# Next tile's gather moved to the head of GpSimd's turn, its indices held in an on-chip table; first expert weights ordered before the stores of x

## The edit

The slot indices of all routed tiles are loaded once, by one DMA of single 4-byte elements, into a table `tokens` (a column per tile). It is issued on the SyncE queue after the write of the table to DRAM and before the first routed expert's weights. The gather copies its column to `slot_idx` on GpSimd in place of the DMA of indices, and in the loop it stands first in the turn, ahead of the first broadcast; the very first gather (of tile 5) stays where it was and waits for the table. `row_is_shared` moves into `y`'s space to make room. At the start of the stage the three first loads of w1 are issued ahead of the three stores of x.

```diff
+                for c in EARLY:
+                    sp.dma_start(w1_in_rows[:, c, :], fc1_w[0, c * 128:(c + 1) * 128, :]).then_inc(w1_in[c], 16)
                 for lo, hi in APART:
                     sp.dma_start(total_rows[0:N, :].rearrange("(t p) d -> p t d", p=P)[lo:hi],
                                  x_rows[lo:hi]).then_inc(total_out, 16)
                 sp.dma_start(total_rows[N:N + S, :].rearrange("(p r) d -> p r d", r=2),
                              x_rows[0:S // 2, 0:2, :]).then_inc(total_out, 16)
-                for c in EARLY:
-                    sp.dma_start(w1_in_rows[:, c, :], fc1_w[0, c * 128:(c + 1) * 128, :]).then_inc(w1_in[c], 16)
...
                 sp.wait_ge(merged_out, 16)
+                with nc.allow_non_contiguous_dma(reason="a column per tile"):
+                    sp.dma_start(tokens[:], slot_token[SHARED * S:, :].rearrange("(j s) o -> s j o", s=S)[:, :, 0:1]
+                                 ).then_inc(tokens_in, 16)
...
                 def gather(j, again):
                     if again:
                         pool.wait_ge(x_turned, j - SHARED)
-                    nc.gpsimd.sem_inc(go, 1)
-                    nc.gpsimd.dma_start(slot_idx[:], slot_token[bass.ds(j * S, S), :]).then_inc(idx_in, 16)
-                    pool.wait_ge(idx_in, 16 * (j - SHARED + 1))
+                    nc.gpsimd.tensor_copy(slot_idx[:], tokens[:, bass.ds(j - SHARED, 1), :]
+                                          .rearrange("s o i -> s (o i)")).then_inc(idx_ok, 1)
+                    pool.wait_ge(idx_ok, j - SHARED + 1)
                     nc.gpsimd.sem_inc(go, 1)
                     nc.gpsimd.indirect_dma_start(xg[:], None, token_rows,
                                                  bass.IndirectOffsetOnAxis(ap=slot_idx[:, 0:1], axis=0)).then_inc(xg_in, 16)
...
                 def tile(j, before, again, add=True):
+                    if not isinstance(j, int):
+                        gather(j + 1, True)
                     spread_row(j, 0, again)
...
                     if isinstance(j, int) and j + 1 == SHARED:
                         pool.wait_ge(tables_ok, 1)
-                        pool.wait_ge(merged_out, 16)
+                        pool.wait_ge(tokens_in, 16)
                         pool.wait_ge(token_out, 48)
                     load_row(j + 1, 0, j + 1, True)
-                    if not isinstance(j, int) or j + 1 >= SHARED:
-                        gather(j + 1, not isinstance(j, int))
+                    if isinstance(j, int) and j + 1 == SHARED:
+                        gather(j + 1, False)
```

More of the change, by code:

```diff
@@ L1192, in mixture @@
         xfT = x_space[:, 0:KD * N].rearrange("p (k n) -> p k n", k=KD)
-        slot_idx = fb("slot_idx", [S, 2], I32)
+        slot_idx = fb("slot_idx", [S, 1], I32)
+        tokens = fb("tokens", [S, NTAB - SHARED, 1], I32)
         out_idx = fb("out_idx", [S, 2], I32)
@@ L1230, in mixture @@
         first_f = fb("first_f", [NTAB, S])
-        row_is_shared = fb("row_is_shared", [NTAB, S])
+        row_is_shared = y[0:NTAB, 4 * S:5 * S]
         shared_i = fb("shared_i", [SHARED, S, 2], I32)
@@ L1246, in mixture @@
         row_in = [sem(f"row_in{u}") for u in range(2)]
-        idx_in, xg_in, y_out, go = (sem(s) for s in ("idx_in", "xg_in", "y_out", "e_go"))
+        tokens_in, idx_ok, xg_in, y_out, go = (sem(s) for s in ("tokens_in", "idx_ok", "xg_in", "y_out", "e_go"))
         out_idx_in, y_ok = sem("out_idx_in"), sem("y_ok")
```

## What the kernel has to compute

```python
xf = x.reshape(T, D)                                   # 625 x 768, layer-normed rows
scores = xf @ gate_w + gate_b
scores = scores.at[:, :K_SHARED].set(NEG_INF)          # expert 0 is shared
topv, topi = jax.lax.top_k(softmax(scores), K_ROUTE)   # 3 of 16 experts
combine = zeros.at[arange(T)[:, None], topi].add(topv)
combine = combine.at[:, :K_SHARED].add(1.0)
h = jnp.einsum('td,edh->eth', xf, fc1_w) + fc1_b[:, None, :]   # 768 -> 1536
h = jax.nn.gelu(h, approximate=False)
h = (h - mu) * rsqrt(var + 1e-5) * ln_w[:, None, :] + ln_b[:, None, :]
y = jnp.einsum('eth,ehd->etd', h, fc2_w) + fc2_b[:, None, :]   # 1536 -> 768
return jnp.einsum('te,etd->td', combine, y)
```

## The kernel as it stood

| What | Value |
| --- | --- |
| time, median of three (lowest to highest) | 2220.52 us (2220.02 to 2222.54) |
| the profiled execution: its own time, span | 2237.94 us, 2236.4 us |
| PE busy, DVE, ACT, POOL | 1821.4 us (81%), 1350.6 (60%), 834.2 (37%), 885.6 (40%) |
| second product, line 1501, matmuls x1344 | 453.7 us, mean 496 ns |
| row broadcasts on POOL, line 1363, x112 | 212.4 us; idle before them 114.0 us, of it 62.1 for the ln_b row |
| queue q0 (issued by software) | 22144 packets, 21.97 MB, 5.2% of the span of 16 engines |
| queue q1 (weights among others) | 60994 packets, 202.40 MB, 27.4% |
| chain that ended last: gather of tokens, slot indices | 2% and 1% of the span |

### Profiler output for the unedited kernel

The page is one execution under the profiler, slowest core; times in us unless marked ns, Lnnn a source line. Parts: engine busy times, 40 slices in busy tenths (PEclk is TensorE's granted clock), DMA queues, the critical chain, the costliest instruction groups (busy, mean ns, idle before and its releaser), DMA issues. The chain is left out here.

```text
span 2236.4 us, 35616 instructions
## 1 busy us (share of the span) xinstructions
PE 1821.4 (81%) x8050; PEld 1320.0 (59%) x8051; DVE 1350.6 (60%) x1791; ACT 834.2 (37%) x1837; POOL 885.6 (40%) x887
## 2 busy tenths in 40 slices
PE   0469959999757598999965399999999988998895
PEld 0335547777546456777753276666676665666663
DVE  7976748888769334555543774556335657446542
ACT  0551047777544213333311232335223534324331
POOL 3790016656501103665641245334343333443431
PEclk9999979999978699999987689999999999999998
DMA  9400031111171302222112431476615588646654
GB/s 290 119 1 3 1 79 41 41 44 40 31 179 46 120 0 48 39 38 42 34 23 63 144 113 18 150 246 196 221 29 173 188 302 303 212 149 235 219 167 140
DMA packets 101911, 253.13 MB, mean 113 GB/s; under 512 B 33203, under 2 KB 33961, under 8 KB 101076
## 3 DMA queue, kind: packets, MB, share of 16 engines
q1 hardware_dynamic: 60994, 202.40, 27.4%
q10 hardware_dynamic: 18720, 28.09, 5.4%
q0 software_dynamic: 22144, 21.97, 5.2%
HBM read 221.55 MB, written 32.75 MB: 114 GB/s over the span
## 5 line engine op out<-in xcount | busy, mean ns | idle before, releaser
L1501 PE MATMUL psum<-w,work 128*128 128x384 f32 x1344 | 453.7, 496 | 0.0
L771 POOL DMA_INDIRECT logit_tab<-logit,idx x352 | 339.3, 964 | 260.0 <-issue 124.1
L1501 PEld LDWEIGHTS psum<-w,work 128*128 128x128 f32 x1344 | 259.5, 195 | 173.0 <-issue 11.0
L806 PE MATMUL psum<-fs_hi,pick 125*128 x704 | 250.9, 356 | 68.3 <-ACT pick L852 35.7
L1179 DVE TENSOR_TENSOR w_lo<-w_in_rows,w_hi 128x1536 fp32r<-128x1536 f32 x96 | 181.2, 1939 | 173.8 <-ACT w_hi L1176 163.7
L1363 POOL PARTITION_BROADCAST all_rows<-row x112 | 212.4, 1896 | 114.0 <-DMA row<-in_L_ffn_ln_b 62.1
L806 PE MATMUL psum<-fd_hi,pick 125*128 x704 | 256.1, 364 | 0.1
L904 DVE SCALAR_TENSOR_TENSOR relu<-psum,attn_s 128x768 f32<-128x768 f32 x176 | 161.7, 955 | 143.4 <-PE psum L806 127.0
L806 PE MATMUL psum<-fd_lo,pick 125*128 x704 | 239.8, 341 | 0.0
L806 PE MATMUL psum<-fs_lo,pick 125*128 x704 | 239.8, 341 | 0.0
L806 PEld LDWEIGHTS psum<-fs_hi,pick 125*128 125x128 f32 x704 | 133.7, 190 | 123.2 <-issue 105.3
(11 more groups left out here) (318 smaller groups left out, 2944.2 us busy)
## 6 DMA issues: line engine op xcount, KB each, us to landing
w_in_rows<-in_L_ffn_fc_w SPq DMA_DIRECT2D x96, 768.0 KB, 6.5
w<-in_L_ffn_fc_w SPq DMA_DIRECT2D x96, 768.0 KB, 6.1
rows<-row_tab ACTq DMA_DIRECT2D x92, 256.0 KB
logit_tab<-absent SPq DMA_DIRECT2D x5, 2187.5 KB
pair<-logit_tab SPq DMA_DIRECT2D x5, 2187.5 KB
logit_tab<-logit,idx POOLq DMA_INDIRECT x352
weights<-in_L_gnn_W1s SPq DMA_DIRECT2D x1, 2304.0 KB
weights<-in_L_gnn_W1d SPq DMA_DIRECT2D x1, 2304.0 KB
```

What stands on the lines that cost most here:

```text
L771: nc.gpsimd.indirect_dma_start(logit_tab[k], bass.IndirectOffsetOnAxis(ap=idx[:, u:u + 1], axis=0), logit[:, u, :], None).then_inc(scatter ...
L806: last = nc.tensor.matmul(psum[0:EB, to + lo:to + hi], pick[:, i, v, side * EB:(side + 1) * EB], parts[side][half][:, bass.ds(tiles[2 * (i ...
L1501: last = nc.tensor.matmul(bank[3 + b][:, 0:HALF], hT[:, c, :], w2[:, c, b * HALF:(b + 1) * HALF], start=(c == 0), stop=(c == KF - 1))
```

## Forecast, written ahead of the run

TensorE was taken to set the pace, stopping 30.6 us for gathered tokens. Gains of 22 us, less 4 for the table, plus 1 at the start, made 19 us: 2220.5 - 19 = 2201.5 us, range 2191 to 2214 us.

## Measured

New time over old: 1.0115, so slower.

The changed kernel takes 2248.27 us (median of four runs, 2243.0 to 2249.27) against 2220.27 us for the kernel before in the same comparison: a ratio of 1.0115 (95% interval 1.0094 to 1.0137), so it is 1.15% slower (28 us by the medians), where 19 us faster was forecast. The profiled execution took 2248.24 us.

A forecast was written before the change was run, and what follows sets the result against it.

The forecast's parts named there:

- the waits for tokens go: Routed tiles: with the gather ordered about a step ahead, TensorE's nine waits for gathered tokens, 30.6 us in all, should vanish.
- 22 us of the 30.6 are kept: Routed tiles: of 30.6 us of removed token waits, 22 us stay gained, as VectorE's split or small headroom limits some tiles.
- the table: Before the first routed expert: 3968 small packets take up to 20 us, delaying the weights queued behind; 4 us lost.
- the start: Start of the stage: first weights come earlier, but ScalarE then waits for the later stores; 1 us gained.
- The strongest way to the other side: Table packets delay weights 20 us, token waits become weight and VectorE waits; 10 us kept, about 2230 us; slower by over 0.2%: 0.06.

## Looking back

### Why the prediction was wrong

**The cause.** GpSimd's first row broadcast of each turn was put behind the early gather, and the gather waits until TensorE has transposed the tile before. So the broadcast starts just when VectorE makes the late split of the next expert's weights, and stretches it from 5.09 to 6.55 us; all 14 changes of expert show the long split now, 3 of 14 did before. That split is what TensorE's next first product waits for. Holding the broadcast in the otherwise unchanged kernel cost 0.71% (16 us). Letting it go first in the changed kernel, with the gather still early, won back 1.4% of the time (31 us) and put the kernel at 0.9975 of the time before. In the profiled executions this swap shortened the loop over routed tiles from 751.9 to 725.4 us: 19.5 us of it TensorE's idle time, 7.0 us its matmuls. The slow first slices of the product, 9.8 to 10.9 instead of about 8.7 us, come only in part from the longer wait: with the broadcast first they were still slow after 13 of the 14 changes, against 2 before the change.

**Step that held: the waits for tokens go.** They did: 30.6 us in nine tiles before, none after.

**Step that failed: "22 us of the 30.6 are kept".** With the broadcast out of the way, the early gather kept 2.2 us in the loop (727.6 to 725.4 us). All nine waits lay in tiles at whose end the expert changes, and there VectorE, not the gather, sets the next start. This is the timeline of one of them in the kernel before:

```profile
1753.53 1.54 PE L1462 MATMUL psum<-ident,work 128*128 128x128 f32 x6 [3.28 <-DMA work<-token_rows,slot_idx]
1754.35 5.08 DVE L1179 TENSOR_TENSOR w_lo<-w_in_rows,w_hi 128x1536 fp32r<-128x1536 f32 x3
...
1754.87 7.61 PE L1501 MATMUL psum<-w,work 128*128 128x384 f32 x16
...
1759.35 1.01 DVE L1686 TENSOR_TENSOR xgT_lo<-psum,xgT_hi 128x512 fp32r<-128x512 f32 x2
...
1762.02 1.15 PE L1477 MATMUL psum<-w_hi,xgT_hi 128*128 128x512 f32 x3
```

TensorE waited 3.28 us for tokens. Had it not, its next first product could still not have begun before VectorE finished at 1759.35 + 1.01 = 1760.36 us, having split without a pause: 1.66 us before it did. The nine tiles summed in this way (0, 1.6, 1.2, 1.0, 0, 0, 2.2, 1.8 and 0.3 us) give about 8 us that could be kept, not 22, by an estimate that takes VectorE's work as it lay. The prediction named this limit and quoted 13.4 us of such waits, but did not ask where in each tile VectorE's chain ended. The kernel with only the table and the new order of the first loads, the gather late, was 15 us faster than before (0.9931). In its profile 10.0 us of that lie in the loop, where 25 us of the waits for tokens went and all 14 late splits were short, and 5.0 us ahead of it, a stretch in which executions differ by as much (below). Of the 7.8 us between the early and the late gather in the loop, 6.7 us are TensorE's idle time (43.4 against 36.7 us); where they come from was not tested.

**Step that was missing: what else moves when the gather moves.** The diff puts the gather ahead of the first broadcast, on an engine that took its work in that order, so the gather's wait (11.33 us in one tile) became the broadcast's. The prediction followed the gather to its early place and said nothing of the broadcast behind it, so its sum has no term for it. The broadcast's reader on VectorE was not held up by it (in the changed kernel that operation waited for TensorE alone, 152.5 us); its neighbour was.

Over the 22 whole steps from the first routed tile on, the loop took 727.56 us before (1438.92 to 2166.48 us) and 751.94 us after (1424.90 to 2176.84 us), 24.4 us more: 2.2 us kept, less about 26.5 us that the held broadcast cost. TensorE's idle time within them rose from 44.0 to 63.0 us, that is 19.0 us of it; the remaining 5.4 us are slower matmuls. That last figure is small because the kernel before ran slowly elsewhere, after its waits for tokens: the 16 matmuls at 1754.87 us above took 7.61 us, where they take 5.3 at full rate. With 24 idle-time transposes added to the changed kernel, which leave VectorE's split as long, the time fell by 1.13% (25 us); they brought the first slices to full rate after 10 of the 14 changes. That is back at the time of the kernel before (1.0002), which had slow stretches of its own.

**Terms mis-sized: the table and the start.** The table of 3968 single elements was put at up to 20 us, with 4 us of loss to the weights behind it. It landed 3.9 us after its issue, and ScalarE, which makes the first part of each split, waited 1.2 us in all for the first routed expert's weights, against 1.3 us in the kernel before. A mean packet of another queue, carrying 1 KB, was the wrong measure for elements of 4 bytes on this one. The reordered first loads were counted as 1 us, and the runs do not settle their worth: from the mixture's start to the first product of the first routed tile it took 180.7 us before (1258.2 to 1438.9) and 179.9 us after (1245.0 to 1424.9), but 174.2 us in the kernel with the added transposes, which does the same up to there. The four kernels with the new order took 172.1 to 179.9 us, the two with the old one 180.7 and 184.1.

**The strongest way to the other side**, weights held back by the table's packets and the waits for tokens turning into waits for weights and VectorE, had half of it: the waits did turn into waits for VectorE, but not through the table. Its 2230 us lay nearer the 2248 us measured than the forecast did.

The Trainium skill bears on the stretched split and on the slow start. Its page "SBUF — State Buffer", section "Who interferes with whom", states that a VectorE instruction with two SBUF inputs contends with a GpSimd instruction that reads SBUF. The weight split has two SBUF inputs and the broadcast reads SBUF, and the trace agrees: 6.55 against 5.09 us. For VectorE's 2-port perf mode, of which it says that `tensor_tensor` has none, the page has whoever issues second blocked for the whole of the other's instruction. Here both grew, the split by 1.46 us and the broadcast from 1.79 to 2.39 us, and neither by the other's whole length. Its page "TensorE: Matmul & The Clock Gate", section "HAM oscillation — how this bites in real kernels", states that waits between batches of matmuls make the next batch start at the lower clock; the trace agrees in all 14 changes of the changed kernel, with granted clocks of 0.76 to 0.85 over the first slices after waits of 3.6 to 5.8 us, but not in every wait: after waits of about 2.1 us the kernel before had 0.83 in one tile (1571.65 us) and 1.00 in another (1695.71 us).

### What to carry to other kernels

A wait that a profile charges to one transfer is worth only the distance to the next thing that could have ended in its place: read, tile by tile, when the runner-up finished, before summing. When an instruction moves to the head of an in-order engine's turn, its wait is inherited by all that stands behind it, so ask for each of those not only who reads its result but which other engine will be working beside it at its new moment. Two calls that swapped places on an engine with 40% busy time were worth 1.4% of this kernel.

### What the runs showed of the hardware

- A row broadcast on GpSimd beside a three-slice fp32 split on VectorE cost the split 1.46 us (5.09 to 6.55 us) in all 14 changes of the changed kernel and in 13 of 14 of the kernel with the broadcast held. The broadcast took 2.39 us in the first, against 1.79 us ahead of the split, and 1.8 to 3.1 us in the second. A 128x1 copy (1.00 us) and the ordering of an indirect DMA (1.67 us) on GpSimd beside the same split cost it nothing: 5.09 us.
- TensorE's granted clock over the slices after a wait was 0.83 where it had stood idle for 3.59 us, and 1.00 where 24 transposes of an identity (2.78 us) lay in that wait. Work whose result nobody uses made the kernel 1.13% faster. After waits of about 2.1 us both were seen.
- A DMA of 3968 elements of 4 bytes, 128 partitions by 31, landed 3.9 us after its issue.
